# Two-stage cross-attention on one core: VectorE, ScalarE, GpSimd and TensorE orders of the pair loop rearranged

### Which function is being tuned?

```python
# x, ctx: (16, 256, 512) fp32
q = x @ w_q.T;  k = ctx @ w_k.T;  v = ctx @ w_v.T
probs = softmax(q @ k.T / sqrt(512))              # (16, 256, 256)
x1 = x + alpha * (probs @ v) @ w_o.T
g_x   = (g_w @ ctx + g_b).T                       # (512, 128) per batch
theta = (theta_w @ x1 + theta_b).T                # (512, 128)
phi   = phi_w @ ctx + phi_b                       # (128, 512)
y = ((theta @ phi) / 512 @ g_x).T
out = batchnorm(w_w @ y + w_b) + x1
```

### What does the change do?

- VectorE: the tT addition (`join_side`) comes ahead of both `gram_close`; `weigh_sums` comes after `row_maxima(1)`; `pT_part(0)` comes ahead of the first `vo_part`; `gram_squares(1)` comes ahead of `x1_part(1, ...)`; VectorE makes all four low parts of `mix` in pairs 1 to 6, of which it made two.
- GpSimd: in pairs 1 to 6 it makes only the sums `mix_raw`, in pair 0 all four low parts as before, and before pair 0 two of them.
- ScalarE: `v_sums` comes after the vo join is kept; `cross_copy(0, ...)` comes ahead of `x1_part(1, ...)`.
- TensorE: `delta` and `theta_product` run the matmuls with the high part of `vo` and `x1` first and wait for its low part only ahead of the rest; in pair 0, M1 of the vo products comes ahead of the scores.

```diff
--- before.py
+++ after.py
@@ -514,9 +514,16 @@
                 mm.then_inc(wg_done, 1)
                 product(bank[WG_BIAS_BANK][:, 0:L], lambda _: gb_parts, lambda _: ww_parts, 1).then_inc(wg_done, 1)
 
-            def delta(b, lt):
-                product(bank[DELTA_BANK[b][lt]][:], lambda k: cut(pT, every, b, lt * KS + k, every),
-                        lambda k: cut(vo, every, b, k, every), KS).then_inc(delta_done, 1)
+            def delta(b, lt, low_rows=None):
+                at = bank[DELTA_BANK[b][lt]][:]
+                for k in range(KS):
+                    for n, p_part in enumerate(pT):
+                        pe.matmul(at, p_part[:, b, lt * KS + k], vo[0][:, b, k], start=(k == 0 and n == 0), stop=False)
+                if low_rows is not None:
+                    pe.wait_ge(vo_lo, low_rows)
+                for k in range(KS):
+                    mm = pe.matmul(at, pT[0][:, b, lt * KS + k], vo[1][:, b, k], start=False, stop=(k == KS - 1))
+                mm.then_inc(delta_done, 1)
 
             def w_g_phi(batches, to_bank=T1_BANK):
                 for n, b in enumerate(batches):
@@ -529,11 +536,14 @@
                     mm.then_inc(t1_done, 1)
 
             def theta_product(dst, b, at, rows_split):
-                def x1_row(k):
+                for k in range(KL):
+                    pe.wait_ge(x1_hi, rows_split[k])
+                    for n, w_part in enumerate(theta_w):
+                        pe.matmul(dst, w_part[:, k], x1[0][:, b, k, at], start=(k == 0 and n == 0), stop=False)
+                for k in range(KL):
                     pe.wait_ge(x1_lo, rows_split[k])
-                    return cut(x1, every, b, k, at)
-
-                product(dst, lambda k: cut(theta_w, every, k, every), x1_row, KL).then_inc(theta_done, 1)
+                    mm = pe.matmul(dst, theta_w[0][:, k], x1[1][:, b, k, at], start=False, stop=(k == KL - 1))
+                mm.then_inc(theta_done, 1)
 
             def theta_rows(b, rows_split, to_banks=THETA_BANK):
                 theta_product(bank[to_banks[b]][:], b, every, rows_split)
@@ -583,6 +593,9 @@
 
             def pair(p, first=False, last=False):
                 two, four = counts(pe, p, 2, [0, 1, 2, 3, 4]), counts(pe, p, 4, range(-2, 9))
+                if first:
+                    pe.wait_ge(tT_lo, 1)
+                    v_product(M1, VO_CHAIN, opens=True)
                 pe.wait_ge(tT_lo, four[4])
                 pe.wait_ge(xT_lo, two[1])
                 scores(0)
@@ -590,7 +603,7 @@
                 scores(1)
                 if not first:
                     pe.wait_ge(out_made, four[-2])
-                v_product(M1, VO_CHAIN, opens=True)
+                    v_product(M1, VO_CHAIN, opens=True)
                 if first:
                     pe.wait_ge(gram_read, 1)
                     pe.wait_ge(ov_sum_lo, 2)
@@ -619,13 +632,12 @@
                     w_g_phi([0] if last else [0, 1])
                 pe.wait_ge(probs_made, two[2])
                 pe.wait_ge(pT_lo, two[1])
-                pe.wait_ge(vo_lo, four[2])
+                pe.wait_ge(vo_hi, two[2] if first else four[4])
                 for lt in range(KL):
-                    delta(0, lt)
-                pe.wait_ge(vo_lo, four[4])
+                    delta(0, lt, four[2])
                 pe.wait_ge(pT_lo, two[2])
                 for lt in range(KL):
-                    delta(1, lt)
+                    delta(1, lt, four[4])
                 if last:
                     theta_rows(0, [four[1], four[2]], LAST_THETA_BANK)
                     pe.wait_ge(t1_made, two[1])
@@ -1000,7 +1012,6 @@
                     return
                 if not last:
                     c_sums(loads[16], kept=p)
-                v_sums()
                 exp(0)
                 if not last:
                     xT_part(0, loads[32])
@@ -1009,6 +1020,7 @@
                 if not last:
                     xT_part(1, loads[32])
                 keep_join(vo_side, VO_JOIN, vo_done, seven[2], vo_copied)
+                v_sums()
                 u_part()
                 if not last:
                     cT_part(0, loads[32], seven[1])
@@ -1029,10 +1041,10 @@
                 for lt in range(KL):
                     x1_part(0, lt)
                 mix_part(N2C, four[6])
+                cross_copy(0, 0, four[5])
+                cross_copy(0, 1, four[6])
                 x1_part(1, 0)
-                cross_copy(0, 0, four[5])
                 x1_part(1, 1)
-                cross_copy(0, 1, four[6])
                 cross_copy(1, 0, four[7])
                 cross_copy(1, 1, four[8])
                 mix_part(T3, four[7])
@@ -1425,10 +1437,10 @@
                 if first:
                     first_order()
                     return
-                weigh_sums(loads[16])
                 row_maxima(0)
                 turn_squares(0)
                 row_maxima(1)
+                weigh_sums(loads[16])
                 turn_squares(1)
                 for b in range(2):
                     invert_sums(b)
@@ -1442,8 +1454,8 @@
                 u_part()
                 if not last:
                     cT_part(0, two[3])
+                pT_part(0)
                 vo_part(0, HALF[0], in_halves(VO_SEED), four[1])
-                pT_part(0)
                 vo_part(0, HALF[1], in_halves(VO_CHAIN), four[4])
                 vo_part(1, HALF[1], vo_side, four[2])
                 vo_part(1, HALF[0], in_halves(VO_JOIN), four[3])
@@ -1463,19 +1475,21 @@
                 lo(mix, mix_hi, four[5], (every, T1), mix_raw[:, T1], mix_lo)
                 x1_rows(1)
                 gram_squares(0, [four[5], four[6]], two[3])
+                lo(mix, mix_hi, four[6], (every, N2C), mix_raw[:, N2C], mix_lo)
+                gram_squares(1, [four[7], four[8]], two[4])
                 for lt in range(KL):
                     x1_part(1, lt)
-                lo(mix, mix_hi, four[6], (every, N2C), mix_raw[:, N2C], mix_lo)
-                gram_squares(1, [four[7], four[8]], two[4])
+                lo(mix, mix_hi, four[7], (every, T3), mix_raw[:, T3], mix_lo)
+                lo(mix, mix_hi, four[8], (every, N4C), mix_raw[:, N4C], mix_lo)
                 t1_part(0)
                 t1_part(1)
                 theta_part(0)
                 join(tT_side, TT_JOIN, TT_CHAIN, tT_done, seven[10], two[4], tT_copied, tT_joined)
                 tT_part(UPPER, 0, in_halves(TT_SEED), four[5])
                 theta_part(1)
+                join_side(tT_side, TT_CHAIN, tT_done, seven[12], tT_joined)
                 for b in range(2):
                     gram_close(b, landed[32 * BLOCKS], two[b + 3])
-                join_side(tT_side, TT_CHAIN, tT_done, seven[12], tT_joined)
                 for b in range(2):
                     gram_part(b, two[b + 3])
                 out_rows(0, 0)
@@ -1508,7 +1522,7 @@
                 pool.wait_ge(mix_hi, count)
                 pool.tensor_tensor(mix[1][:, n], mix_raw[:, n], mix[0][:, n].bitcast(F32), ALU.subtract).then_inc(mix_lo, 1)
 
-            def mixes(made, sides_loaded, shared=False):
+            def mixes(made, sides_loaded, lows):
                 pool.wait_ge(cT_loaded, sides_loaded)
                 mix_sum(T1, C12, C11, ALU.subtract)
                 pool.wait_ge(mix_made, made[1])
@@ -1516,16 +1530,15 @@
                 mix_sum(T3, C22, C12, ALU.subtract)
                 pool.wait_ge(mix_made, made[2])
                 mix_sum(N4C, mix_raw[:, N2C], C21, ALU.add)
-                if not shared:
-                    mix_part(T1, made[1])
-                    mix_part(N2C, made[2])
-                else:
+                if lows is None:
+                    return
+                if lows[0] == T3:
                     pool.wait_ge(mix_lo, made[2])
-                mix_part(T3, made[3])
-                mix_part(N4C, made[4])
+                for n in lows:
+                    mix_part(n, made[n + 1])
 
             pool.wait_ge(w_lo, 4 * KH)
-            mixes(range(5), 16, shared=True)
+            mixes(range(5), 16, [T3, N4C])
             for n, which in enumerate((S3, S1, N2, S4)):
                 pool.wait_ge(ov_hi, 4 + n)
                 pool.tensor_tensor(ov[1][:, which], sums_raw[:, n], ov[0][:, which].bitcast(F32),
@@ -1543,7 +1556,7 @@
             def pair(p):
                 loads, four = counts(pool, p, 16, [32]), counts(pool, p, 4, range(5, 9))
                 pool.wait_ge(c_summed, four[8])
-                mixes([None] + [four[n] for n in range(5, 9)], loads[32], shared=not isinstance(p, int))
+                mixes([None] + [four[n] for n in range(5, 9)], loads[32], range(4) if isinstance(p, int) else None)
 
             pair(0)
             pool.wait_ge(xT_lo, 3)
```

### Where does the old version spend its time?

How to read it: one execution, slowest core, us unless ns; L and a number is a source line. 1 busy time by engine, 2 the same in 40 slices (tenths; PEclk the granted TensorE clock), 3 DMA queues, 4 the chain that set the end, 5 groups by cost and what they waited for, 6 DMA issues and landing times.

```text
span 398.5 us, 7417 instructions
## 1 busy us (share of the span) xinstructions
PE 379.8 (95%) x2513; PEld 345.3 (87%) x2513; DVE 342.3 (86%) x623; ACT 238.8 (60%) x502; POOL 78.6 (20%) x63
## 2 busy tenths in 40 slices
PE   8999899989899999989999999999999899999985
PEld 5889898879889889979989889898989799898974
DVE  5799979998898879979899879989799779988586
ACT  4779947845665567635755566636765557634353
POOL 0046641425002040024002050024102050020000
PEclk9999999999999999999999999999999999999999
DMA  7994267476444853476435854367425864043523
GB/s 222 378 261 152 79 187 255 147 246 245 138 122 150 303 182 119 132 216 252 146 86 171 310 188 132 121 189 283 149 81 171 292 214 132 8 124 133 158 81 106
DMA packets 58638, 70.35 MB, mean 177 GB/s; under 512 B 5248, under 2 KB 48512, under 8 KB 55680
## 3 DMA queue, kind: packets, MB, share of 16 engines
q1 hardware_dynamic: 56752, 67.41, 52.0%
q10 hardware_dynamic: 1872, 2.75, 2.2%
HBM read 51.26 MB, written 18.89 MB: 176 GB/s over the span
## 4 chain that ended last, share of the span: by engine, by line
DVE 51%; PE 13%; issue 12%; DMA 10%; ACT 7%; SPq 5%; DVEq 1%; ACTq 0%
DVE vo_lo L1065 8%; DMA gram_blocks<-gram_moved 5%; PE bank L455 5%; SPq L271 5%; DVE xb L1326 4%; DVE xb L1294 4%; DVE rows_moved L1219 4%; DVE t_sides L1130 3%; DVE gram_blocks L1141 3%; DVE xT_lo L1065 2%; DVE c_sides L1065 2%; ACT probs L864 2%; DVE gram_lo L1065 2%; PE bank L473 2%; DVE pT_lo L1257 2%
## 5 line engine op out<-in xcount | busy, mean ns | idle before, releaser
L1509 POOL TENSOR_TENSOR mix_lo<-c_raw,mix_hi 128x512 fp32r<-128x512 f32 x18 | 23.9, 1344 | 174.5 <-DVE mix_lo L1065 148.6
L473 PE MATMUL bank<-mix_hi,qk_hi 128*128 128x256 f32 x128 | 37.0, 289 | 5.4 <-DVE probs L1126 4.6
L473 PE MATMUL bank<-ov_hi,mix_hi 128*128 128x256 f32 x128 | 36.8, 288 | 4.1 <-ACT bank L785 4.1
L1505 POOL TENSOR_TENSOR c_raw<-cT_raw 128x512 f32<-128x512 f32 x16 | 21.9, 1366 | 94.3 <-ACT c_raw L766 75.7
L493 PE MATMUL bank<-t_sides,xT_hi 128*128 128x256 f32 x128 | 36.9, 288 | 1.1 <-DVE t_sides L1130 1.1
L475 PE MATMUL bank<-mix_hi,qk_lo 128*128 128x256 f32 x128 | 36.2, 283 | 0.0
L495 PE MATMUL bank<-t_sides,xT_lo 128*128 128x256 f32 x128 | 36.2, 283 | 0.0
L494 PE MATMUL bank<-t_sides,xT_hi 128*128 128x256 f32 x128 | 36.2, 283 | 0.0
L474 PE MATMUL bank<-ov_lo,mix_hi 128*128 128x256 f32 x128 | 36.2, 283 | 0.0
L475 PE MATMUL bank<-ov_hi,mix_lo 128*128 128x256 f32 x128 | 36.2, 283 | 0.0
L474 PE MATMUL bank<-mix_lo,qk_hi 128*128 128x256 f32 x128 | 36.2, 283 | 0.0
(11 more groups left out here) (195 smaller groups left out, 1290.5 us busy)
## 6 DMA issues: line engine op xcount, KB each, us to landing
cT_raw<-ctx_t SPq DMA_DIRECT2D x8, 1024.0 KB, 4.9
xT_raw<-x_t SPq DMA_DIRECT2D x8, 1024.0 KB, 8.1
xb<-x SPq DMA_DIRECT2D x16, 512.0 KB, 3.9
c_raw<-ctx_n SPq DMA_DIRECT2D x7, 1024.0 KB, 6.7
out<-xb SPq DMA_DIRECT2D x14, 512.0 KB, 2.8
gram_moved<-gram_blocks SPq DMA_DIRECT2D x16, 256.0 KB, 2.4
gram_blocks<-gram_moved SPq DMA_DIRECT2D x64, 64.0 KB, 2.2
moved<-blocks SPq DMA_DIRECT2D x16, 256.0 KB, 2.5
```

Source lines behind the costliest of these rows:

```text
L473: pe.matmul(at, ahi, bhi, start=(opens and n == 0 and kt == 0), stop=False, skip_group_check=True)
L1505: pool.tensor_tensor(mix_raw[:, n], one, other, op).then_inc(mix_made, 1)
L1509: pool.tensor_tensor(mix[1][:, n], mix_raw[:, n], mix[0][:, n].bitcast(F32), ALU.subtract).then_inc(mix_lo, 1)
```

### How long did it take before?

| what | before |
|---|---|
| median of 3 runs | 397.84 us (397.75 to 399.14) |
| the profiled execution, its own time | 400.07 us |
| its span in the profile | 398.5 us |
| TensorE matmul busy | 379.8 us (95%), 2513 instructions |
| VectorE busy | 342.3 us (86%), 623 instructions |
| ScalarE busy | 238.8 us (60%) |
| GpSimd busy | 78.6 us (20%), 63 instructions |
| granted TensorE clock | 1.00 |

### What happened to the run time?

The kernel now needs 2.4% less time.

| what | before | after |
|---|---|---|
| median | 398.49 us (397.75 to 399.21) | 389.22 us (388.16 to 389.68) |
| ratio after / before | | 0.9764, 95% interval 0.9733 to 0.9795 |
| the profiled execution, its own time | 400.07 us | 389.17 us |
| its span | 398.5 us | 387.6 us |

What follows compares the result with a forecast made beforehand. The prediction took TensorE to bound the kernel, busy 379.8 of 398.5 us, with only idle time to win. Gains of 8.6 us less 1.5 us of new waits, net 7 us, gave 390.8 us, between 387.5 and 395.5.

Steps and rivals of the forecast that it cites:

- The tT addition ahead of the closings: Loop pairs: M4 of the tT products waits 4.6 us for the addition behind the closings; moving it first gives 4.0 us.
- The weighing and v_sums later: Loop: they hold up row maxima and exponentials, so M6's bank copy; of its 4.4 us wait, 3.0 us come back.
- Two more low parts for VectorE: Six pairs: 0.69 us apiece added on VectorE; about 1 of 1.4 us returns without mutual slowing with GpSimd.
- High parts first: Loop, delta and theta: their 1.3 us wait for low parts shrinks, a gain of 0.8 us.
- M1 ahead of the first scores: First pair: M1 fills the scores' 1.1 us wait for t_sides, a gain of 0.8 us.
- New waits at the pair's end: Six pairs: TensorE, arriving earlier, waits for tT join, gram_lo or tT_lo, 0.25 us each, a loss of 1.5 us.

### Why was the prediction right in time and wrong in its main term?

**The main cause** is a step that the prediction gave no term of its own: in pairs 1 to 6 VectorE makes the second batch's gram squares ahead of that batch's x1 low parts, and ScalarE makes the first batch's cross copies ahead of the second batch's x1 high parts. Alone in the kernel before, these few lines made 398.7 us into 391.2 (ratio 0.981, interval 0.9769 to 0.9852). With them alone put back in the changed kernel it took 395.4 us, 6.0 us more than the changed kernel with the addition put back (389.4 us), which lost nothing. What they do: ScalarE's copies no longer queue behind an x1 part that itself waits for x1, so VectorE loses its pauses of 0.31 and 0.50 us in a pair. The squares of the second batch no longer stand behind 1.28 us of low parts. Counted from the turn of the phi blocks that ended the pair before, their transposes start at 30.98 us in the kernel before (214.59 - 183.61) and at 29.38 us with this order alone (208.69 - 179.31), 1.6 us earlier, and 2.3 us earlier in the next pair. The blocks are then back from DRAM when the closings want them; VectorE had waited 8.1 us in all for them before, and does not wait with this order alone.

The closings, the Gram parts, the output rows and the tT parts follow on VectorE in a fixed order. The next pair's scores need the last of the tT parts, and VectorE's weighing and row maxima come behind them; the exponentials, and the bank copy that M6 of the vo products waits for, come behind the row maxima. The chain of work that ended last in the kernel before passes there (start us, us, what; `rows_moved` is the weighing, `bank` on ACT the copy):

```profile
185.61 1.86 DVE rows_moved L1219 x2
187.47 0.61 DVE row_max L1233
...
192.37 0.50 ACT bank L785
```

So what the closings lost was handed on to the next pair: this chain set the pace, and it had so little slack that removing a wait beside it gained nothing.

**The tT addition ahead of the closings, 4.0 us: this step failed.** M4, one of the seven half-size products of tT, waited 4.6 us in six pairs for an addition on VectorE. The prediction took this as time that moving the addition gives back. Alone, the move measured 398.74 us against 398.69, no gain: M4's wait vanished from the rows, and the waits for the bank copy and for gram_lo grew from 4.4 to 6.3 and from 0.5 to 1.8 us. With the addition alone put back in the changed kernel, nothing was lost either (389.4 us). A wait of TensorE was removed while the chain that set the pair, over the gram blocks, stayed as long.

**The weighing and v_sums later, 3.0 us: right in kind, too large.** The prediction held that they delay the row maxima, the exponentials and so the bank copy that M6 waits for. Put back alone they cost about 2 us (391.2 us against 389.4 with the addition put back; single runs lie between 390.1 and 392.9), and TensorE's wait for the bank copy went from 1.2 to 4.0 us. With the 7.5 us of the gram order this comes to about the 9.3 us of the whole change. The weighing in its old place took 2.16 us beside GpSimd's sums of context blocks; in its new place, with GpSimd idle, it took 0.76.

**Two more low parts for VectorE, paid back because GpSimd no longer slows it: right in kind.** The prediction reckoned 1.4 us of work a pair with about 1 us back, and then left the remaining 0.4 us out of its sum without a reason; the runs show nothing to put there. With these low parts back on GpSimd the kernel took 388.9 us, the same. VectorE then has about 1.2 us less work in a pair, and two of its low parts take 2.35 instead of 1.28 us beside GpSimd's two. This agrees with what the Trainium skill's page "SBUF — State Buffer", section "Who interferes with whom", states: a VectorE instruction with two SBUF inputs contends with a GpSimd instruction that reads SBUF. The prediction looked for the slowing on the t parts (1.80 us before); with the low parts back on GpSimd it fell on the x1 parts instead.

**High parts first, 0.8 us, and M1 ahead of the first scores, 0.8 us: not tried by themselves.** TensorE's wait for low parts fell from 1.3 to 0.2 us in the rows. That this gave time is not shown. The kernel before with the gram order alone (391.2 us, ratio 0.981) and the changed one with only the weighing and v_sums put back (391.2 us, ratio 0.9782) differ by the addition, the low parts, high parts first, M1 and the place of `pT_part(0)`, and their ratios agree within the noise. In the first TensorE waits 1.0 us for low parts and 3.1 us for the bank copy, in the second 0.2 and 4.0 us: what high parts first took away may have come back at the copy, which is argued and not tried. In pair 0 the wait of 1.1 us for the scores went and others came: 1.5 us for wg_sides, a low part from VectorE (0.3 before), and 0.4 us for a low part from GpSimd. The pair ended 0.65 us later, so nothing of the 0.8 us for M1 shows at its end. That M1 in its new place causes the new waits is argued, not shown.

**New waits at the pair's end, 1.5 us: they did not come.** The prediction set 0.25 us a pair against the gains. In the rows after, no loop pair waits there for the addition, gram_lo or tT_lo (the one wait for gram_lo, 0.7 us, is in pair 0), because the chain that the prediction overlooked had been shortened. With the gram order put back the stops there are back.

So the time came out near the forecast partly by luck. The prediction took TensorE's idle rows in the loop as what there was to win, and that sum was about right. But it put nearly half of its gains down to an edit that gave nothing, and the same change happened to hold the edit that did give them. It counted on 7 us and 9.3 were measured. Two figures were there to warn: VectorE's closings waited 8.1 us for DMA, and the chain of work that ended last lay for 51% on VectorE and for 13% on TensorE while TensorE was 95% busy.

Open: whether the order on VectorE or that on ScalarE carries more of the 7.5 us, as they were moved together; and what high parts first, M1 and `pT_part(0)` are worth each.

### What carries over to other kernels?

When the busiest engine waits in several places of a loop, ask which chain closes the loop from one round to the next, before pricing its waits one by one: here a wait of 4.6 us could be taken away with no gain, and a change of order that none of TensorE's waits named gave 7.5 us. Work that starts a round trip through DRAM goes ahead of work that only feeds the engine beside it, and a copy that such work needs must not stand in its engine's order behind something that waits. In a loop with a long serial chain, judge a reordering by where the idle time reappears, with one edit at a time.

### What did the runs show of the hardware?

TensorE's idle rows understate a stop. Ahead of M4, one of the half-size tT products, in one pair of the kernel before:

```profile
223.29 0.28 PE L475 MATMUL bank<-c_sides,qk_lo 128*128 128x256 f32 x1
224.32 0.38 PE L473 MATMUL bank<-mix_hi,qk_hi 128*128 128x256 f32 x1 [0.75 <-DVE probs L1126]
224.54 0.28 PE L474 MATMUL bank<-mix_lo,qk_hi 128*128 128x256 f32 x1
```

Running matmuls of this size start 0.12 us apart, each recorded as 0.28 us. Here the starts are 1.03 and then 0.22 us apart, so the stop cost 0.91 + 0.10 = 1.01 us, and the row says 0.75. That fits with TensorE's busy time falling by 3.6 us (379.8 to 376.2) with the same 2513 matmuls: a part of each stop had been counted as busy. Counted from start to start (0.12 us for 256 columns, 0.23 us for 512), the stops in the loop fell by 11.2 us, as much as the loop itself became shorter (11.25 us).

VectorE's slowing beside GpSimd moved with the overlap and not with the instruction: 1.80 us for the t parts before (0.75 alone), 2.35 us for the x1 parts with the low parts back on GpSimd (1.28 alone), 1.95 to 2.82 us for the weighing in the loop pairs before (0.76 alone), while GpSimd's own two took 2.54 and 2.55 us.
